# One fused VectorE instruction per head for scale, mask and row maximum of the cross scores

## The diff under test

Each head's 120 columns now go through one `tensor_tensor_reduce`: (scores + mask) times LOGIT into cross_y, and the row maximum into its column of cross_mx. The mask is prepared once divided by LOGIT. The semaphore s_max of the cross side is no longer used: TensorE and GpSimd both wait for s_y, which is raised by the last head's instruction.

```diff
+LOWEST = -3e38
...
-                step(dve.tensor_scalar(mask_c[:, :, :], mask_c[:, :, :], MASK_SCALE, None, ALU.mult))
+                step(dve.tensor_scalar(mask_c[:, :, :], mask_c[:, :, :], MASK_SCALE / LOGIT, None, ALU.mult))
...
                         dve.wait_ge(C.s_scores, unit(b2, k2))
                         if k2 >= 2 or it.has(off2 - 1):
                             dve.wait_ge(C.s_u, unit(b2, k2 - 2))
-                        dve.scalar_tensor_tensor(out=y3,
-                                                 in0=C.s_bank[:, 0:HU * CTX].rearrange("p (h n) -> p h n", h=HU),
-                                                 scalar=LOGIT,
-                                                 in1=mask_c[:, t2, :].unsqueeze(1).to_broadcast([P, HU, CTX]),
-                                                 op0=ALU.mult, op1=ALU.add).then_inc(C.s_y, 1)
-                    if both[1]:
-                        dve.wait_ge(C.s_y, unit(b2, k2))
-                        dve.tensor_reduce(out=C.mx[:, r2, :], in_=y3, axis=AX.X, op=ALU.max).then_inc(C.s_max, 1)
+                        for q in range(HU):
+                            head = slice(q * CTX, (q + 1) * CTX)
+                            last = dve.tensor_tensor_reduce(out=C.y[:, r2, head], in0=C.s_bank[:, head],
+                                                            in1=mask_c[:, t2, :], scale=LOGIT, scalar=LOWEST,
+                                                            op0=ALU.add, op1=ALU.max,
+                                                            accum_out=C.mx[:, r2, q:q + 1])
+                        last.then_inc(C.s_y, 1)
...
-                    pool.wait_ge(C.s_max, unit(b, kk))
+                    pool.wait_ge(C.s_y, unit(b, kk))
```

More of the change, by code:

```diff
@@ L843, in shifts @@
                     s3 = A.s_bank[:, :].rearrange("p (h n) -> p h n", h=HU)
-                    y3 = C.y[:, r2, :].rearrange("p (h n) -> p h n", h=HU)
                     if both[0]:
```

## The computation

```python
logits = jnp.einsum('bhqd,bhkd->bhqk', qh, kh) / jnp.sqrt(DEPTH)   # 32 x 16 x 256 x 120
logits = logits + mask * -1e9          # mask (1, 1, 256, 120)
attn = jax.nn.softmax(logits, axis=-1)
out = jnp.einsum('bhqk,bhkd->bhqd', attn, vh)
```

## The kernel as it stood

| | |
|---|---|
| time, median of 3 | 1808.75 us (1808.65 to 1810.84) |
| the profiled execution | 1816.29 us, span 1814.5 us |
| granted TensorE clock, mean | 0.957 |
| busy over the span | PE 87%, DVE 89%, ACT 66%, POOL 51% |
| busy in 600 to 900 us (attention), of 300 us | PE 283.62, DVE 285.40, ACT 232.12, POOL 235.44 |
| granted clock in 600 to 900 us | 0.99 |
| cross_y pass (L859) | 256 times, 648 ns each |
| cross_mx pass (L866) | 256 times, 653 ns each |
| self_mx, self_u (L847, L852) | 256 times, 682 and 692 ns each |
| cross_u on GpSimd (L999) | 256 times, 987 ns each |

### Profiler output for the unedited kernel

How to read it: one execution, slowest core, us unless ns; L and a number is a source line. 1 busy time by engine, 2 the same in 40 slices (tenths; PEclk the granted TensorE clock), 3 DMA queues, 4 the chain that set the end, 5 groups by cost and what they waited for, 6 DMA issues and landing times. The chain is left out here.

```text
span 1814.5 us, 51869 instructions
## 1 busy us (share of the span) xinstructions
PE 1581.8 (87%) x20148; PEld 1225.3 (68%) x20148; DVE 1608.6 (89%) x2767; ACT 1193.6 (66%) x2041; POOL 917.3 (51%) x892
## 2 busy tenths in 40 slices
PE   0179999999999999999999999987699999885999
PEld 0157888888888888878888888875244444332888
DVE  5758999999999999999999999985499899899887
ACT  0046777777778777777777777765466699743332
POOL 5025887787778778777777877776000000000000
PEclk9889999999999999999999999987699999998999
DMA  3034444344344434434343443421337746662565
GB/s 101 12 97 114 126 121 116 115 124 124 109 126 122 125 110 129 124 109 131 110 130 109 133 120 111 128 65 56 121 135 295 282 153 239 226 224 77 169 231 179
DMA packets 226025, 246.20 MB, mean 136 GB/s; under 512 B 51696, under 2 KB 184064, under 8 KB 225792
## 3 DMA queue, kind: packets, MB, share of 16 engines
q1 hardware_dynamic: 225792, 243.02, 42.5%
HBM read 137.11 MB, written 99.35 MB: 130 GB/s over the span
## 5 line engine op out<-in xcount | busy, mean ns | idle before, releaser
L1013 POOL TENSOR_TENSOR self_p_lo<-self_p,self_p_hi 128x512 f16<-128x512 f32 x256 | 297.0, 1160 | 112.8 <-ACT self_p L739 112.6
L999 POOL TENSOR_TENSOR cross_u<-cross_y,cross_mx 128x480 f32<-128x480 f32 x256 | 252.7, 987 | 137.4 <-DVE cross_mx L866 136.1
L1013 POOL TENSOR_TENSOR cross_p_lo<-cross_p,cross_p_hi 120x512 f16<-120x512 f32 x256 | 297.2, 1161 | 7.1 <-ACT cross_p L739 7.0
L1138 PE MATMUL banks<-x_hl,w_gu_t 128*128 128x512 f16 x528 | 202.9, 384 | 27.4 <-DVE x_hl L1394 11.1
L737 ACT ACTIVATE self_p_hi<-banks 128x512 f16<-128x512 f32 x256 | 152.8, 597 | 84.7 <-PE banks L607 84.5
L1139 PE MATMUL banks<-x_hl,w_gu_t 128*128 128x512 f16 x528 | 202.5, 383 | 0.0
L1140 PE MATMUL banks<-x_hl,w_gu_t 128*128 128x512 f16 x528 | 202.3, 383 | 0.0
L1067 POOL PARTITION_ALL_REDUCE stats<-stats x5 | 1.8, 350 | 389.7 <-DVE stats L1060 389.7
L737 ACT ACTIVATE cross_p_hi<-banks,shift 120x512 f16<-120x512 f32 x256 | 179.3, 700 | 17.2 <-PE banks L607 16.7
L852 DVE SCALAR_TENSOR_TENSOR self_u<-banks,self_mx 128x512 f32<-128x512 f32 x256 | 177.0, 692 | 8.8
L847 DVE TENSOR_REDUCE self_mx<-banks 128x4 f32<-128x512 f32 x256 | 174.5, 682 | 10.4 <-PE banks L573 9.8
(11 more groups left out here) (219 smaller groups left out, 5165.3 us busy)
## 6 DMA issues: line engine op xcount, KB each, us to landing
q_stack<-q_scratch SPq DMA_DIRECT2D x192, 128.0 KB, 2.8
q_scratch<-q_t SPq DMA_DIRECT2D x64, 256.0 KB, 2.7
x_scratch<-x SPq DMA_DIRECT2D x64, 256.0 KB, 2.1
x_hl<-x_parts_scratch SPq DMA_DIRECT2D x28, 512.0 KB, 5.0
k_blk<-k_scratch SPq DMA_DIRECT2D x192, 64.0 KB, 2.7
raw_gate_scratch<-stage SPq DMA_DIRECT2D x16, 768.0 KB, 3.3
slot_in<-raw_gate_scratch SPq DMA_DIRECT2D x16, 768.0 KB, 4.3
up_scratch<-f_up SPq DMA_DIRECT2D x12, 768.0 KB, 4.1
```

Of the source, the lines that this page charges most:

```text
L999: pool.tensor_tensor(C.u[:, r, :].rearrange("p (h n) -> p h n", h=HU), C.y[:, r, :].rearrange("p (h n) -> p h n", h=HU), C.mx[:, r, :].uns ...
L1013: pool.tensor_tensor(att_.p_lo[0:n, kk % 4, :], att_.p32[0:n, kk % 2, :], att_.p_hi[0:n, kk % 4, :], ALU.subtract).then_inc(att_.s_lo, 1)
L1138: pe.matmul(bank, w_gu_t[:, k, 0, cols], hi, start=k == 0, stop=False)
```

## On the chip

The kernel now needs 3.0% less time.

The changed kernel took 1757.28 us (median of 4 runs, 1752.7 to 1757.66), against 1809.8 us for the kernel before beside it. The ratio is 0.9698, 95% interval 0.9682 to 0.9715: 52.5 us faster. The profiled execution took 1757.66 us, with a span of 1755.9 us. The profiled execution of the kernel before (1816.29 us) lies 6.5 us above the median of its runs, so differences between the two profiles are a few us larger than the gain in time.

What follows compares the result with a forecast made beforehand. VectorE was taken to pace the attention stage, TensorE next. VectorE's 26 to 110 us saving was capped by TensorE's 54 us of waits, less a small new wait: likeliest gain about 39 us, so 1770 us, range 1742 to 1812 us.

Steps and rivals of the forecast that it cites:

- the mechanism: Attention stage: VectorE sets the pace by a few per cent; four fused instructions relieve it by 0.1 to 0.43 us a unit.
- The price of a short fused instruction: Cross pass on VectorE: about 0.21 us a head, 0.82 us for four, or 1.15 us if accumulator reads cost extra.
- The feared large fixed cost of a short custom instruction: Cross pass on VectorE: 0.4 us fixed a head gives about 1895 us, 0.33 us gives 1830 us; chance of slower 0.17.
- less than half of the 115 us would be gained: Attention stage: VectorE gains 26 to 110 us in all, but the likeliest gain is about 39 us, TensorE being next bound.
- what TensorE can give back: Attention stage: TensorE can give back only its waits, 44.5 us for self_u and 9.9 us for cross_o, some 54 us.
- a new wait: TensorE's next cross scores need s_y, now after four heads, 0.2 to 0.5 us later than after the first pass; small.
- The earlier maxima: Cross side of the attention stage: GpSimd gets its maxima a little earlier, which is worth nothing.

## Afterwards

### Why the prediction was right

The forecast was 1770 us (1742 to 1812), a gain of about 39 us; the kernel took 1757.3 us against 1809.8 us, a gain of 52.5 us (ratio 0.970, 0.968 to 0.972). The direction and the mechanism held, and the size of the gain was put a quarter too low.

**The main cause.** Before the change VectorE set the pace of the attention stage, and the change takes 0.45 us off it in each of 256 units. This is shown from both sides. With an extra VectorE instruction that puts 0.43 us a unit back, after the results are handed on, the changed kernel took 1804.5 us, against 1811.2 us for the kernel before on the same chip. With 12 small matmuls a unit taken from TensorE in the kernel before, the time did not move (1811.9 beside 1812.0 us). Nor did an iteration of eight units at full clock (granted clock 1.00), with 35.12 against 35.13 us.

**The price of a short fused instruction was right.** It was worked out from a 3072-element instruction of the same kind as its elements plus 0.08 us, 0.82 us for four heads, with 1.15 us if each read of the accumulator cost its own time. The trace has 0.80 us, against 1.25 us for the two passes, so 0.45 us a unit or 115 us in all. The feared large fixed cost of a short custom instruction, which would have made the kernel slower, is not there. (The two times given for that case, 1895 and 1830 us, are 1898 and 1827 us by the terms beside them.)

**That less than half of the 115 us would be gained was right, and TensorE is a part of the reason.** VectorE held for different lengths by the cross scores of a unit gives this table. The first, third, fourth and fifth times were taken on one chip, and that of the change on another, whose kernel before was 1.4 us faster.

| VectorE held in a unit | kernel | time | iteration at full clock |
|---|---|---|---|
| 0.57 us | one maximum for the four heads | 1751.9 us | 33.15 us |
| 0.80 us | the change | 1757.3 us | 33.38 us |
| 1.01 us | the change and a filler of 0.21 us | 1772.5 us | 33.93 us |
| 1.23 us | the change and a filler of 0.43 us | 1804.5 us | 35.02 us |
| 1.25 us | before | 1811.2 us | 35.13 us |

The three steps of some 0.22 us, each worth 54 to 59 us of VectorE's time, change the kernel by 5, 15 and 32 us. Conversely the matmuls whose removal was worth nothing before were worth 15 us after the change (1757.3 to 1742.4 us). That is 15 us for about 50 us of TensorE's busy time, so TensorE is not the only bound behind VectorE. With less work for VectorE an iteration takes 33.15 us, with less for TensorE 33.06 us, and no run took work from both or from ScalarE. What VectorE no longer works it mostly waits: 49 us for ScalarE's part of q_t (the transposed queries), where before it waited under 10 us for it. What paces the stage at 33.1 us stays open.

**The step that was mis-sized is what TensorE can give back.** The prediction took TensorE's listed waits, 54 us for self_u and cross_o, as the most that could be gained, and came to 39 us; for the 15 us between the two it named a new wait, but no sum that gives 15 us. The 54 us were not given back: the listed waits fell from 54.4 to 20.4 us, by 34 us. The measured 52.5 us lies so near to 54 us by luck, since two further terms that the prediction left out filled the gap. In the two profiles the stage became 57.5 us shorter by the last start of self_mx (1200.7 to 1143.2 us), because TensorE's busy time shrank as well: for nearly the same number of matmuls (15668 in 1020 us before, 15611 in 960 us after) it was 963.9 us before and 941.7 us after.

- One term is waits that no list shows. A matmul's record lasts 0.17 us and more while the next can start 0.03 us behind it, so short waits lie inside the recorded busy time. In an iteration at full clock TensorE was busy for 33.14 us before and 32.78 us after with the same 550 matmuls, by estimate 10 us over 28 iterations.
- The other is the clock. In the profile of before it fell in seven iterations of that stretch, and each such fall added about 1.3 us of busy time, by estimate 9 us; after the change it did not fall there. In time a fall cost less, about 1.2 us each, 7 us of the 57.5 us for the six after the start-up. The 57 matmuls fewer are the rest.

The clock is not the main cause: with VectorE's time put back it was still 1.00 in 300 to 600 us, and the gain was gone; and at full clock the change still takes an iteration from 35.13 to 33.38 us.

**The new wait that was forecast hardly appeared.** TensorE's next cross scores now wait for all four heads instead of for the first pass. TensorE's listed wait for that is 1.3 us in the whole kernel, as 24 matmuls of the weighted values stand in front of them.

**The earlier maxima are worth nothing, as forecast.** GpSimd's wait for the cross maxima fell from 135.1 to 47.5 us, the largest movement in any table of waits. Yet with GpSimd's signal put behind VectorE's first job, 1.3 us later in the unit looked at, the kernel took 1761.3 us, 4 us more than the changed one, and that includes VectorE's own added work of about 0.06 us a unit. The transposes of cross_u come a unit later in any case.

The Trainium skill's page "Perfetto Trace Analysis", section "Identifying the Most-Contended Engine", says that TensorE's matmul busy share is not a good measure of how close a kernel is to roofline, and that for VectorE occupancy is a fair one. This case agrees as far as it goes: before the change both stood at about 95% in the stage, and only VectorE's share was a bound.

### What to carry to other kernels

Where two engines are both near 95% busy, take a little work from each by itself and see which of the two moves the time. Here one experiment of that kind (TensorE trimmed, ratio 0.9997) says more than any wait table. Compare it stage by stage at the same granted clock as well, since a few falls of the clock can hide or feign some us. A gain on the pacing engine is worth less the nearer the next bound comes, and here it never was worth its full time: 32, 15 and 5 us for three equal steps of 54 to 59 us. A short fused pass is priced by start to start of a long one of its kind (elements plus the fixed part), not by the duration of its record. Four short ones can still be cheaper than two long passes, since each element goes through the engine once.

### What the runs showed of the hardware

- A fused tensor_tensor_reduce over 120 f32 columns from PSUM has a record of 276 ns but holds VectorE for 0.20 us; over 480 columns it holds it for 0.57 us, over 3072 int16 columns for 3.28 us. All are the elements at 0.96 per ns plus about 0.08 us. Its separate accumulator read (83 ns) starts together with the next instruction and adds nothing.
- The Trainium skill's page "VectorE: DVE Perf Modes", section "The TRN2 errata — SBUF-src ops pay a fixed extra latency per instruction", says of instructions that read from SBUF that many small tiles pay a fixed cost each, and advises 512 elements or more. The fused instruction reads its scores from PSUM and its mask from SBUF, and no run here separates the two. That a cost is paid by each instruction the trace shows here too: four heads took 0.80 us and one instruction over the same 480 columns 0.57 us, 0.08 us for each of the three extra instructions. It was still the smaller cost beside a second pass of 0.57 us.
- A VectorE instruction that waits for the one before it on the same engine starts later than one that doesn't. In the kernel before, cross_mx started 0.68 us after cross_y (480 columns), and the instruction behind cross_mx, which needs nothing of it, 0.57 us after cross_mx. With 512 columns, self_u started 0.72 us after self_mx, whose maxima it needs (709.30 and 710.02 us), and cross_y 0.61 us after self_u. So the two-pass form also paid about 0.1 us a unit for its own hand-over.
- In the kernel before, the granted clock fell to half for about 3.4 us at a time: from 349 to 353 us it was 0.73, 0.50, 0.50 and 0.56 in the four windows of 1 us. An iteration with such a fall took 36.28 us in place of 35.13 us. In front of this fall TensorE had waited 1.43 us for self_u and had been at work again for about 1.5 us. The same wait of 1.4 us stands in the iterations without a fall, so these rows do not show what brings one on.
